# Graph network layer on one core: VectorE's order of work within a chunk of the edge convolution

**Trace summary.** How to read it: one execution, slowest core, us unless ns; L and a number is a source line. 1 busy time by engine, 2 the same in 40 slices (tenths; PEclk the granted TensorE clock), 3 DMA queues, 4 the chain that set the end, 5 groups by cost and what they waited for, 6 DMA issues and landing times. The chain is left out here.

```text
span 4104.3 us, 105324 instructions
## 1 busy us (share of the span) xinstructions
PE 2732.3 (67%) x35364; PEld 2322.7 (57%) x35364; DVE 2735.4 (67%) x5976; ACT 1369.6 (33%) x4059; POOL 2375.5 (58%) x2008
## 2 busy tenths in 40 slices
PE   1655555565556377777777777877737777777772
PEld 1443444344434266666766666666737776777772
DVE  6866766766667364454554454544569999998897
ACT  1533333333333211111111111110126666666662
POOL 3376767777777635555555555555535555555552
PEclk9995555555555588988888888888968889888886
DMA  7433333333342188877777778777736666666663
GB/s 266 159 142 141 142 142 126 142 141 142 142 105 92 63 322 292 292 272 286 274 286 289 281 267 298 269 283 283 283 135 229 226 233 223 224 224 229 223 222 97
DMA packets 228302, 870.94 MB, mean 212 GB/s; under 512 B 89443, under 2 KB 148707, under 8 KB 183074
## 3 DMA queue, kind: packets, MB, share of 16 engines
q1 hardware_dynamic: 167130, 728.90, 49.4%
q10 hardware_dynamic: 9768, 96.89, 6.0%
q0 software_dynamic: 51232, 42.56, 3.4%
HBM read 670.80 MB, written 197.52 MB: 212 GB/s over the span
## 5 line engine op out<-in xcount | busy, mean ns | idle before, releaser
L710 POOL DMA_INDIRECT slot_table<-w_pay,w_slot x1568 | 1780.4, 1135 | 1152.2 <-PEq L1222 518.0
L1224 PE MATMUL pL<-p_parts,p_adj 128*128 128x144 bf16 x12250 | 972.6, 241 | 348.1 <-issue 237.0
L1224 PEld LDWEIGHTS pL<-p_parts,p_adj 128*128 128x128 bf16 x12250 | 884.1, 105 | 433.6 <-issue 428.3
L1036 PE MATMUL pA<-ohk,ohb 128*128 128x98 bf16 x3200 | 362.1, 278 | 524.7 <-ACT adj L1072 298.1
L1036 PEld LDWEIGHTS pA<-ohk,ohb 128*128 128x128 bf16 x3200 | 261.4, 133 | 656.8 <-ACT adj L1072 364.4
L1600 ACT ACTIVATE h_all<-c_rows,c_ac 128x48 f32<-128x48 f32 x2401 | 561.3, 323 | 81.7 <-DVE c_ac L1569 81.7
L1072 ACT ACTIVATE adj<-pA 128x392 bf16<-128x392 f32 x800 | 368.3, 494 | 550.0 <-remote 315.9
L1476 POOL TENSOR_TENSOR c_msg<-c_msg 128x637 f32<-128x637 f32 x196 | 232.8, 1188 | 445.8 <-DVE c_msg L1538 445.8
L797 ACT ACTIVATE w_hid<-w_pH,b1c 96x512 f32<-96x512 f32 x196 | 133.7, 682 | 932.9 <-PE w_pH L745 442.7
L1675 PE MATMUL cG<-c_tabp,c_ohT 128*128 128x81 bf16 x7056 | 381.0, 225 | 5.0 <-issue 2.6
L1675 PEld LDWEIGHTS cG<-c_tabp,c_ohT 128*128 128x128 bf16 x7056 | 357.0, 115 | 6.6 <-issue 3.0
(11 more groups left out here) (277 smaller groups left out, 3272.0 us busy)
## 6 DMA issues: line engine op xcount, KB each, us to landing
p_adj<-adj_table SPq DMA_DIRECT2D x250, 1568.0 KB
c_lanes<-lane_table SPq DMA_DIRECT2D x150, 768.0 KB, 6.9
adj_table<-adj ACTq DMA_DIRECT2D x50, 1568.0 KB
c_rows<-slot_table SPq DMA_DIRECT2D x255, 255.0 KB, 4.3
slot_table<-zero SPq DMA_DIRECT2D x42, 1249.5 KB
c_lanes<-lane_table SPq DMA_DIRECT2D x50, 832.0 KB
w_attr<-in_edge_attr_dram SPq DMA_DIRECT2D x49, 640.0 KB
slot_table<-w_pay,w_slot POOLq DMA_INDIRECT x1568
```

The costliest lines, as they stand in the source:

```text
L710: pool.indirect_dma_start(slotT, bass.IndirectOffsetOnAxis(ap=slot[:, t:t + 1], axis=0), pay[:, t, :], None, bounds_check=SLOTS - 1, oob_i ...
L1036: m = nc.tensor.matmul(pA[:, n % 2, j * KG:(j + 1) * KG], ohb[:, b % OB, g * (PT // 2) + j, :], ohk[:, b % OB, g * (PT // 2) + j, :])
L1224: x_ = nc.tensor.matmul(pL[:, half, o * H3:(o + 1) * H3], adj[:, q, n * P:(n + 1) * P], parts[:, n, :, :].rearrange("p t f -> p (t f)"), s ...
```

**Old kernel.**

- time, median of three runs: 4111.21 us
- the profiled execution's own time: 4106.33 us
- its span: 4104.3 us
- granted TensorE clock, mean over the span: 0.776
- TensorE matmul / weight load busy: 2732.3 us (67%) / 2322.7 us (57%)
- VectorE busy: 2735.4 us (67%)
- ScalarE busy: 1369.6 us (33%)
- GpSimd busy: 2375.5 us (58%)
- VectorE busy in the stretch from 3100 to 3580 us: 435.58 of 480 us
- TensorE matmul busy in that stretch: 367.27 us

**Reference program.**

```python
def _L1_gnn_ref(h, edge_index, edge_attr, distances, atom_z, node_mult, batch, W1, b1, W2, b2, emb, adaptW, gamma, beta):
    src, dst = (edge_index[0], edge_index[1])
    gate = jax.nn.silu(edge_attr @ W1.T + b1) @ W2.T + b2
    ei = emb[atom_z[src]]
    ej = emb[atom_z[dst]]
    adapt_logit = jnp.sum(ei * (ej @ adaptW.T), axis=-1, keepdims=True)
    gate = gate + adapt_logit
    cw = jnp.where(distances < CUTOFF, 0.5 * (jnp.cos(jnp.pi * distances / CUTOFF) + 1.0), 0.0)
    mj = node_mult[dst]
    msg = gate * h[dst] * (cw * mj)[:, None]
    agg = jax.ops.segment_sum(msg, src, num_segments=N)
    tot = jax.ops.segment_sum(mj, src, num_segments=N)
    agg = agg / jnp.clip(tot, 1e-08, None)[:, None]
    x = h + agg
    ...
```

**Modification.** VectorE's body of a chunk is put into another order. Before: products, (sums of the last block), destination one-hot of two chunks ahead, row reduction, source one-hot, scaling, messages of the chunk before, (row ends cast). After: products, row reduction, (sums of the last block), scaling, (row ends cast), destination one-hot, source one-hot, messages. The operations, their operands and the other engines' programs stay as they are.

```diff
                             nc.vector.tensor_tensor(banks(pr[:, 0:2 * QB, :]), banks(es_of(k, 0, 2 * QB)), g_of(k)[:, :, :, W1c:WD],
                                                     ALU.mult).then_inc(s_pr, 1)
+                            dve.wait_ge(s_pr, i + 1)
+                            nc.vector.tensor_reduce(ad[:, k % 2, 0:n], pr[:, 0:n, :], AX, ALU.add).then_inc(s_ad, 1)
                             if c_ == NCK - 1 and started(it, k, NCK):
                                 take_sums(S - 1)
+                            dve.wait_ge(s_ad, i + 1)
+                            nc.vector.tensor_tensor(ac[:, k % 2, 0:n], ad[:, k % 2, 0:n], rows[:, u, CUT[c_]:CUT[c_ + 1], H], ALU.mult).then_inc(s_ac, 1)
+                            if c_ == NCK - 2 and not last:
+                                take_ends(S + 2, (u + 2) % UN, False, it + (u + 2) // UN)
                             if not last or k + 2 < NCK:
                                 k_a = k + 2
                                 spread(k_a, it * UN + k_a // NCK)
-                            dve.wait_ge(s_pr, i + 1)
-                            nc.vector.tensor_reduce(ad[:, k % 2, 0:n], pr[:, 0:n, :], AX, ALU.add).then_inc(s_ad, 1)
                             sources(it, k, i)
-                            dve.wait_ge(s_ad, i + 1)
-                            nc.vector.tensor_tensor(ac[:, k % 2, 0:n], ad[:, k % 2, 0:n], rows[:, u, CUT[c_]:CUT[c_ + 1], H], ALU.mult).then_inc(s_ac, 1)
                             if started(it, k, 1):
                                 messages(it, (k - 1) % (UN * NCK), i - 1)
-                            if c_ == NCK - 2 and not last:
-                                take_ends(S + 2, (u + 2) % UN, False, it + (u + 2) // UN)
```

**Effect.** Run time stayed within half a per cent, up by 0.42%.

The changed kernel took 4127.43 us, the median of 15 runs (4112.34 to 4136.0); the kernel before, beside it, 4108.82 us (4098.53 to 4123.26, 15 runs). The ratio is 1.0042, with a 95% interval of 1.003 to 1.0054: slower by about 19 us. The profiled execution took 4131.9 us, its span is 4130.2 us.

The account below looks back on a forecast made before the run. VectorE, nearly always busy, was taken to bound the convolution's 49 blocks of 20 us. 0.8 + 0.6 - 2.1 + 0.2 + 1.2 was put at about plus 0.4 us a block, some 20 us: 4128 us, between 4072 and 4155.

Parts of the forecast that it names:

- the three terms of the loss: VectorE, convolution, per block: dependent starts 0.8 us, later sums 0.6 us, waits for GpSimd 2.1 us before, 0.2 and 1.2 after.
- 0.8 + 0.6 - 2.1 + 0.2 + 1.2: Convolution block, us: dependent starts, later sums, old GpSimd waits removed, waits left in chunks one and three, wait in chunk two.
- with rounding and casts: Remark on the convolution block's sum, which the prediction put at about plus 0.4 us a block.
- Dependent operations in a row, 0.8 us a block: VectorE, three chunks not covered by the gather wait: reduction behind products, scaling behind reduction, 0.28 us a chunk, about 0.8.
- the 0.14 of the prediction: VectorE: a dependent operation starts 0.06 us after the one ahead ends, an independent one 0.08 before: some 0.14 us each.
- The sums 0.6 us later, and the wait for the gather with them: Fourth chunk: sums behind the reduction delay TensorE's aggregation and gather, so VectorE's 1.33 us wait moves along, plus 0.6 us.
- Waits for GpSimd, 2.1 us before and 1.4 us after (0.2 and 1.2): VectorE's one-hots, first three chunks: 2.1 us before; after, 0.2 in chunks one and three, 1.2 in chunk two.
- The way in which it would have ended faster: Second chunk: VectorE keeps both one-hots ahead of GpSimd, the last 1.2 us fall away, about 4078 us; faster by over 0.2%: 0.38.

**Why the prediction was right.**

The prediction said 4128 us, and the kernel took 4127.43. It had the three terms of the loss and their signs. That it hit the number within 1 us is luck: 0.3 us a block were taken off the sum without a reason, and two of its terms were off by as much together.

- **The main cause.** The change costs 0.44 us in each block of 20.17 us, 22 us in 49 blocks. The fourth chunk alone loses 0.48 us, because the sums of the last block, behind the reduction, end 0.59 us later and the next block's gather on TensorE hangs on them. In the other three chunks the gain and the loss cancel: less waiting for GpSimd gives back 0.88 us, dependent waits take 0.83 us. The two are told apart by cutting GpSimd's subtractions to 49 elements, from 588 or 637, in both orders: there is next to nothing to give back then, and the changed order is slower by 107 us (4067.31 against 3959.94), in part by TensorE's clock in the fourth chunk.
- **The sum.** 0.8 + 0.6 - 2.1 + 0.2 + 1.2 is 0.7 us a block, some 34 us in 49, which gives about 4145 us. The prediction wrote 0.4 us, "with rounding and casts", and nothing that it showed stands behind the 0.3 us taken off. No run shows such a term for the casts: moved alone in the old order they cost 0.41 us a block, and in the new order they save about 22 us in the kernel. The measured 0.44 us comes about otherwise: the fourth chunk grew by 0.48 us and not 0.6, and the waits for GpSimd shrank by 0.88 us and not 0.7.
- **Dependent operations in a row, 0.8 us a block.** Right. Without GpSimd's waits the three chunks outside the wait for the gather grew by 0.25, 0.25 and 0.33 us. In the trace the reduction starts 0.58 us after the start of a product that lasts 0.55, where an independent operation starts 0.47 us after it: 0.11 us for this pair, for the 0.14 of the prediction.
- **The sums 0.6 us later, and the wait for the gather with them.** Right in its mechanism: they end 1.35 us after the chunk's start for 0.76. The fourth chunk grew by 0.48 us, the chain behind the sums having become 0.08 us shorter. With the sums put back alone in the changed kernel that chunk fell by 0.41 us. But 0.25 us a block were lost again in the next chunk, where VectorE now came while GpSimd was subtracting, and of the kernel's time only 7.6 us went, which isn't clear of the noise. The prediction left out that TensorE's clock has a share: in the block that was looked at it ran at 0.51 for 2.75 us after 3.10 us of idleness. The kernel before lost about as much (its gather ran at 0.50; the chain took 4.76 us in the mean, 4.68 after the change and 3.75 with the clock at 1.00), so that it cancelled here. With the short subtractions it didn't: there the fourth chunk lost 1.36 us; over the 47 blocks with sums of a last one, 0.59 us were the later sums and 0.83 us the chain behind them.
- **Waits for GpSimd, 2.1 us before and 1.4 us after (0.2 and 1.2).** The difference of 0.7 us was nearly right, the parts less so. Taken as the difference to the kernels with short subtractions, the waits of the first three chunks were 0.77, 1.16 and 0.60 us before and 0.12, 0.97 and 0.56 us after: 2.53 and 1.65. The step that was off is that in the first and third chunk the one-hots come when GpSimd is nearly done, with about 0.2 us of waiting left. That holds for the one-hots, but in the third chunk the scaling ahead of them waits, 0.82 us for 0.18. And the product of a single column at the start of a block, which took 0.67 us in the mean before and takes 0.19 us undisturbed, wasn't in the sum; after the change it takes 0.30 us.
- **The way in which it would have ended faster**, both one-hots in a row ahead of GpSimd, did not come: where VectorE's first one-hot is ahead, GpSimd gets its turn between the two, and the second takes 1.92 us for 0.95. (1.2 us less in 49 blocks is 59 us, so by its own term that case was 4069 us and not 4078.)
- **The two parts of the change don't add up.** The new order without the early casts took 4149.0 us against 4111.54 (37 us slower), the early casts alone 4126.23 against 4107.09 (19 us slower), and both together are 19 us slower. Each moves VectorE against GpSimd's two subtractions by some tenths of a microsecond, and what that costs depends on where the other has put it. Giving the third chunk alone its old order back was expected to save 14 us; it brought that chunk back to 4.62 us, and the kernel took 4156.99 us, 30 us more than with the whole change. So the agreement of the total with the forecast is better than what was known of its parts.

The Trainium skill ("SBUF — State Buffer", section "Who interferes with whom") states that a VectorE instruction with both inputs in SBUF contends with a GpSimd instruction that reads SBUF, and one with at most one such input outside the modes that take two ports doesn't. The traces agree: the product of a single column, the scaling and the source one-hot read SBUF twice and were stretched to as much as 1.21, 1.14 and 1.93 us, while the big products and messages, whose second input is in PSUM, and the reductions kept their 0.55, 0.76 and 0.55 us. The destination one-hot, with one such tensor, was stretched too, to as much as 1.99 us; which mode it ran in no run shows.

**What to carry to other kernels.**

Where two engines exclude each other in certain operations, write down when in a period each of them asks, and cost a new order by who comes first at each of these meetings; an operation of 0.17 us at the wrong moment waits as long as a big one. Put an operation that other engines' chains hang on (here 0.3 us of sums that free an accumulator) ahead of everything that can follow it, but expect part of the gain to turn into waiting at the next meeting (here 0.25 of 0.41 us a block). Parts of a reordering can't be judged alone: 37 and 19 us here made 19 together. And add up a forecast's terms once more before the total is written: a remainder without a row behind it is a guess.

**What the runs showed of the hardware.**

- With GpSimd waiting, two such operations of VectorE in a row aren't kept together: GpSimd went between the two one-hots in the second and the fourth chunk of the changed kernel (source one-hot 1.90 us in the mean in both, 0.95 us with short subtractions).
- Of the casts of strided fp32 columns to bf16 one waited and one didn't. With the casts moved alone, the cast of 26 columns took 0.20 us for 0.17 and ended 0.04 us after GpSimd's first subtraction in the usual block; in the one block where it came in the middle of a subtraction (3899.12 to 3900.37 us) it took 0.70 us and ended 0.05 us after it:

```profile
3899.72 0.70 DVE L1501 CAST c_ends<-c_rows 128x26 bf16<-128x26 f32 x1 [0.75 <-DMA c_rows<-slot_table]
```

- The cast of 98 columns took its 0.24 us with GpSimd in a subtraction, in every block of the kernel before (it starts 0.14 us after the subtraction's start and ends 0.79 us ahead of its end).
- The same 13 aggregation matmuls took 1.07 us at a granted clock of 1.00 and 1.76 us at 0.50. The idleness just ahead of them was 3.10 us ahead of a slow group of the changed kernel, but 0.45 us ahead of slow and fast ones alike in the old order with short subtractions.
